# Mixing products as 32x32 matmuls from compact tables, the tables' low parts subtracted on VectorE

**Trace summary.** One profiled execution on the slowest core, in us unless ns is written; L12 is line 12 of the kernel. 1 busy time (PEld: TensorE's weight loads), 2 busy tenths in 40 slices (PEclk: granted clock), 3 DMA queues, 4 the chain that ended last, 5 costly groups with the idle time before them and its releaser, 6 DMA issues. The chain is left out here.

```text
span 8068.9 us, 207185 instructions
## 1 busy us (share of the span) xinstructions
PE 6328.6 (78%) x84432; PEld 5372.9 (67%) x84432; DVE 6224.1 (77%) x13065; ACT 3156.2 (39%) x4505; POOL 1733.1 (21%) x675
## 2 busy tenths in 40 slices
PE   0028888888888888886187778778777599999999
PEld 0027777777777777775166666566666378888888
DVE  8957777777777777777999999999999845555555
ACT  0024444444444444442044444444444333333333
POOL 4612222222222222220033333333333100000000
PEclk9989999999999999998588788778888799999999
DMA  8845555555555555552022323232232166666665
GB/s 343 334 56 100 100 100 100 100 100 100 100 99 100 97 99 99 100 103 51 32 106 115 118 106 127 106 124 109 115 118 114 69 174 173 168 168 172 168 169 151
DMA packets 925196, 1004.86 MB, mean 125 GB/s; under 512 B 65070, under 2 KB 903342, under 8 KB 903470
## 3 DMA queue, kind: packets, MB, share of 16 engines
q1 hardware_dynamic: 924334, 992.40, 46.4%
HBM read 587.44 MB, written 404.82 MB: 123 GB/s over the span
## 5 line engine op out<-in xcount | busy, mean ns | idle before, releaser
L1452 PEld LDWEIGHTS psX<-HL,SB 128*128 128x128 f16 x24384 | 1016.8, 114 | 598.9 <-issue 558.6
L1452 PE MATMUL psX<-HL,SB 128*128 128x64 f16 x24384 | 1043.1, 217 | 370.8 <-DVE SB L1285 354.6
L844 PE MATMUL psV<-ws,X 128*128 128x96 f16 x24768 | 1115.1, 210 | 234.3 <-issue 121.2
L844 PEld LDWEIGHTS psV<-ws,X 128*128 128x128 f16 x24768 | 1104.7, 100 | 243.6 <-issue 126.5
L803 POOL TENSOR_TENSOR X<-raw_x,X 128x2048 f16<-128x2048 f32 x192 | 683.7, 3561 | 2526.2 <-ACT raw_x L922 2526.2
L1285 DVE COPY SB<-Sc 32x2048 f16<-32x2048 f16 x1024 | 1210.7, 1182 | 15.7 <-ACT Sc L1352 5.0
L1335 ACT ACTIVATE HL<-D 128x1024 f16<-128x1024 f32 x256 | 518.5, 2026 | 1361.6 <-PE psX L1452 1229.1
L1388 POOL TENSOR_TENSOR D<-D,stdp 128x1024 f32<-128x1024 f32 x256 | 545.4, 2130 | 1535.2 <-DVE HL L1275 1535.2
L934 ACT ACTIVATE halves<-psV 128x480 f32<-128x480 f32 (+2 forms) x544 | 312.6, 575 | 1302.5 <-PE psV L844 847.5
L859 PE MATMUL psV<-const,U 128*128 128x128 f32 x4096 | 553.0, 297 | 143.8 <-DVE U L712 117.9
L859 PEld LDWEIGHTS psV<-const,U 128*128 128x128 f32 x4096 | 535.5, 212 | 184.6 <-DVE U L712 122.4
(11 more groups left out here) (277 smaller groups left out, 9821.5 us busy)
## 6 DMA issues: line engine op xcount, KB each, us to landing
raw_x<-in_x SPq DMA_DIRECT2D x1248, 128.0 KB, 5.0
x_in<-in_x SPq DMA_DIRECT2D x32, 4096.0 KB, 12.8
coef<-U SPq DMA_DIRECT2D x128, 1024.0 KB, 8.9
D<-coef SPq DMA_DIRECT2D x64, 2048.0 KB, 12.5
coef<-D SPq DMA_DIRECT2D x64, 2048.0 KB, 7.9
G<-coef SPq DMA_DIRECT2D x128, 1024.0 KB, 10.7
out<-O SPq DMA_DIRECT2D x128, 1024.0 KB, 4.5
raw_x<-in_x SPq DMA_DIRECT2D x160, 48.0 KB, 1.8
```

The lines of the kernel that those rows point to most:

```text
L844: mm = pe.matmul(out[:, (j - j0) * NO:(j - j0 + 1) * NO], Xs[xr][:, j, h * P + dx:h * P + dx + P], ws[wr][:, dx], start=(t + dx == 0), sto ...
L1452: mm = pe.matmul(acc[:, :, b], S[:, p, 2 * (HEADS * (f % 2) + b) + q], moving[r][:, 1 - q:3 - q, b], start=(q + t == 0), stop=(q + t == 3))
```

**Starting point.**

| | before |
|---|---|
| median time | 8062.51 us |
| the profiled execution's own time | 8070.65 us |
| its span in the trace | 8068.9 us |
| granted TensorE clock, mean | 0.902 |
| TensorE matmul busy | 6328.6 us (78%), 84432 instructions |
| TensorE weight loads busy | 5372.9 us (67%), 84432 instructions |
| VectorE busy | 6224.1 us (77%), 13065 instructions |
| ScalarE busy | 3156.2 us (39%) |
| GpSimd busy | 1733.1 us (21%) |

**Task.**

```python
x = x + _L0_conv_ref(_gn(x), ...)
...
alpha = jnp.fft.fft2(x, axes=(-2, -1))
A = 1.0 / (omega1[:, None, None, None] - weights_pole1[None])
Bm = 1.0 / (omega2[:, None, None, None] - weights_pole2[None])
S = jnp.einsum('ikpq,oikp,xikq->oxik', weights_residue, A, Bm)
output_residue1 = jnp.einsum('biox,oxik->bkox', alpha, S)
...
x1 = jnp.fft.ifft2(output_residue1, s=(Ny, Nx), axes=(-2, -1)).real
```

**Change tried.**

`SB`, the copies onto its diagonal and the negated identity go. Each product of a 128x128 block-diagonal tile becomes four products of 32x32 tiles, taken from `Sc` as it stands: partitions a to a+32 of the data times 32 columns of `Sc` into partitions a to a+32 of PSUM, for a = 0, 32, 64, 96, one after the other. The low part of the tables is now one VectorE operation for each bank, PSUM minus the high part, written as float16 (`table_low`); ScalarE makes the high part alone. VectorE does `table_low` of the unit ahead after the first half's `low`.

```diff
-            def spread(U, u, x):
-
-                dve.wait_ge(s_low, 4 + 4 * U + 4)
-                dve.wait_ge(mixed, 4 * U + 2 * x + 2)
-                for a in range(4):
-                    ins = dve.tensor_copy(SB[x][32 * a:32 * a + 32, :, :, 32 * a:32 * a + 32],
-                                          Sc[u % 2][32 * a:32 * a + 32, :, UB * x:UB * (x + 1), :])
-                ins.then_inc(s_spread, 1)
+            def table_low(U, u):
+
+                for f in range(4):
+                    m0 = 16 * (f // 2) + 8 * (f % 2)
+                    high, rest = (Sc[u % 2][:, part, :, m0:m0 + 8] for part in range(2))
+                    dve.wait_ge(s_high, 4 * U + f + 1)
+                    dve.tensor_tensor(rest, psG[:, f].rearrange("p (k n) -> p n k", k=8), high, ALU.subtract).then_inc(s_low, 1)
...
                         if not end:
                             low(*nxt, x)
-                            spread(NU * g + u + 1, u + 1, x)
+                            if x == 0:
+                                table_low(NU * g + u + 1, u + 1)
...
-                    empty(U + 1, u + 1, 0)
+                    empty(U + 1, u + 1)
                     high(*nxt, 0)
-                    empty(U + 1, u + 1, 1)
                     high(*nxt, 1)
...
-            def rest(U, u):
-
-                for f in range(4):
-                    m0 = 16 * (f // 2) + 8 * (f % 2)
-                    pe.wait_ge(s_high, 4 * U + f + 1)
-                    pe.matmul(psG[:, f], minus_ident[:], Sc[u % 2][:, 0, :, m0:m0 + 8].rearrange("p n k -> p k n"),
-                              start=False, stop=True, skip_group_check=True).then_inc(s_rest, 1)
-
             def products(g, s, u, x):
 
                 U = NU * g + u
-                pe.wait_ge(s_spread, 4 + 2 * U + x + 1)
+                pe.wait_ge(s_low, 4 + 4 * U + 4)
                 pe.wait_ge(h_ok, 2 * U + x + 1)
-                hl, S = high_low[x], SB[x]
+                S = Sc[u % 2][:, :, UB * x:UB * (x + 1)]
+                terms = ((0, 0), (0, 1), (1, 0))
                 for f in (2 * x, 2 * x + 1):
                     pe.wait_ge(out_ok, 4 * U + f + 1)
+                    pe.sem_inc(tiles_free, 1)
...
                         for q in range(2):
                             for t, (p, r) in enumerate(terms):
-                                mm = pe.matmul(acc[:, :, b], S[:, p, 2 * (HEADS * (f % 2) + b) + q], moving[r][:, 1 - q:3 - q, b],
-                                               start=(q + t == 0), stop=(q + t == 3))
+                                for a in range(0, P, 32):
+                                    w = S[a:a + 32, p, 2 * (HEADS * (f % 2) + b) + q]
...
+                                    mm = pe.matmul(acc[a:a + 32, :, b], w, moving[r][a:a + 32, 1 - q:3 - q, b],
+                                                   start=(q + t == 0), stop=(q + t == 3))
...
                     if not end:
                         coefficients(*nxt)
                     products(g, s, u, 0)
-                    if not end:
-                        rest(U + 1, u + 1)
                     products(g, s, u, 1)
```

More of the change, by code:

```diff
@@ L1179, in mixing_phase @@
         Sc = [sb16(f"Sc{r}", [P, 2, 2 * UB, 32]) for r in range(2)]
-        SB = [sb16(f"SB{r}", [P, 2, UB, P]) for r in range(2)]
         bd = [sb16(f"bd{r}", [P, 2, 2, C, P]) for r in range(2)]
         back_g = sb("back_g", [P, 2, NU])
-        ident, minus_ident = sb("ident2", [P, P]), sb16("minus_ident", [P, P])
         psG = ctx.enter_context(nc.psum_tensor("psG2", [P, 4, 512], F32))
@@ L1188, in mixing_phase @@
         d_stored = [sem(f"d_stored{r}") for r in range(4)]
[L1189 to L1192, removed]
+        bd_ok, band_half, back_ok, lifted = (
+            sem(x) for x in ("bd_ok", "band_half", "back_ok", "lifted"))
+        s_filled, s_high, s_low = (sem(x) for x in ("s_filled", "s_high", "s_low"))
+        h_high, h_low, h_ok, raw_ok, mixed, out_ok, rows_ready, tiles_free = (sem(x) for x in ("h_high", "h_low", "h_ok", "raw_ok", "mixed", "out_ok", "rows_ready", "tiles_free"))
         block = ctx.enter_context(nc.Block())
@@ L1205, in _ @@
         def _(sp):
-            sp.dma_start(ident[:], io["const"][:, CONST["ident"][0]:CONST["ident"][1]]).then_inc(ident_in, 16)
             def rows(g, h):
@@ L1238, in _ @@
         def _(dve):
[L1239 to L1243, removed]
             dve.sem_inc(out_ok, 4)
@@ L1246, in _ @@
             dve.sem_inc(d_stored[3], 16)
-            dve.sem_inc(cleared, 1)
-            dve.wait_ge(cleared, 3)
             def twins(g, s):
@@ L1292, in finish @@
                 dve.wait_ge(raw_ok, 2 * U + f // 2 + 1)
-                dve.wait_ge(mixed, 4 + 4 * U + f + 1)
+                dve.wait_ge(mixed, 8 + 4 * U + f + 1)
                 if u == 0 and f == 0:
@@ L1304, in _ @@
             low(0, 0, 0, 1)
-            spread(0, 0, 0)
-            spread(0, 0, 1)
+            table_low(0, 0)
             def body(g, s, last):
@@ L1333, in high, with empty @@
                     act.wait_ge(d_in[2 * s + u // 2], loaded(g, s))
-                act.wait_ge(mixed, 4 * (NU * g + u) + 2 * x + 2)
+                act.wait_ge(mixed, 4 + 4 * (NU * g + u) + 2 * x + 2)
                 act.activation(high_low[x][:, 0, :, 1:3].rearrange("p q c n -> p q (c n)"), half_block(g, s, u, x).rearrange("p n l -> p l n"), ACT.Identity,
                                scale=H_SCALE).then_inc(h_high, 1)
-            def columns(u, f, part):
-                m0 = 16 * (f // 2) + 8 * (f % 2)
-                return Sc[u % 2][:, part, :, m0:m0 + 8]
-            def empty(U, u, part):
+            def empty(U, u):
+                act.wait_ge(mixed, 4 + 4 * U)
                 for f in range(4):
[L1346 to L1352, removed]
+                    m0 = 16 * (f // 2) + 8 * (f % 2)
+                    act.wait_ge(s_filled, 4 + 4 * U + f + 1)
+                    act.activation(Sc[u % 2][:, 0, :, m0:m0 + 8], psG[:, f].rearrange("p (k n) -> p n k", k=8), ACT.Identity).then_inc(s_high, 1)
             high(0, 0, 0, 0)
             high(0, 0, 0, 1)
-            for part in range(2):
-                empty(0, 0, part)
+            empty(0, 0)
             def body(g, s, last):
@@ L1373, in _ @@
         def _(pool):
-            pool.sem_inc(mixed, 4)
+            pool.sem_inc(mixed, 8)
             pool.sem_inc(s_filled, 4)
@@ L1406, in _ @@
         def _(pe):
-            pe.wait_ge(ident_ok, 1)
             def coefficients(g, s, u):
@@ L1436, in products @@
                 pe.wait_ge(h_ok, 2 * U + x + 1)
-                hl, S = high_low[x], SB[x]
+                S = Sc[u % 2][:, :, UB * x:UB * (x + 1)]
+                terms = ((0, 0), (0, 1), (1, 0))
                 for f in (2 * x, 2 * x + 1):
                     pe.wait_ge(out_ok, 4 * U + f + 1)
+                    pe.sem_inc(tiles_free, 1)
                     acc = psX[:, f].rearrange("p (c b n) -> p c b n", c=2, b=HEADS)
-                    moving = [hl[:, r, f % 2].rearrange("p c (b n) -> p c b n", n=B) for r in range(2)]
+                    moving = [high_low[x][:, r, f % 2].rearrange("p c (b n) -> p c b n", n=B) for r in range(2)]
@@ L1442, in products @@
                     for b in range(HEADS):
[L1443 to L1449, removed]
+                        lone = u == 0 and f == 0 and b == 0
@@ L1450, in products @@
                         for q in range(2):
                             for t, (p, r) in enumerate(terms):
-                                mm = pe.matmul(acc[:, :, b], S[:, p, 2 * (HEADS * (f % 2) + b) + q], moving[r][:, 1 - q:3 - q, b],
-                                               start=(q + t == 0), stop=(q + t == 3))
+                                for a in range(0, P, 32):
+                                    w = S[a:a + 32, p, 2 * (HEADS * (f % 2) + b) + q]
+                                    if lone:
+                                        pe.matmul(acc[a:a + 32, q, 0], w, moving[r][a:a + 32, 1 + q, 0], start=(t == 0), stop=(t == 2))
+                                        continue
+                                    mm = pe.matmul(acc[a:a + 32, :, b], w, moving[r][a:a + 32, 1 - q:3 - q, b],
+                                                   start=(q + t == 0), stop=(q + t == 3))
@@ L1454, in products @@
                     mm.then_inc(mixed, 1)
             coefficients(0, 0, 0)
-            rest(0, 0)
             def body(g, s, last):
```

**Predicted.** VectorE was taken to bind before, a loop after: coefficients 4 us, half the products 4.5, cast to subtractions 7.5, so 16 us a unit, 2.7 less. Over 128 units that saves about 345 us, giving 7720 us, range 7480 to 8850.

**Outcome.** The edit cost 15.7% of the run time.

The kernel became slower: 9327.15 us (median of 4 runs, 9324.5 to 9333.56) against 8062.91 us before (median of 4 runs), a ratio of 1.1569 with a 95% interval of 1.1549 to 1.159, or 1264 us more. The profiled execution took 9333.56 us, with a span of 9331.7 us; its mean granted clock is 0.808 where it was 0.902.

What follows compares the result with a forecast made beforehand.

Steps and rivals of the forecast that it cites:

- VectorE binds before and no longer after: Mixing stage: VectorE sets the pace at 2171 of 2220 us; without the copies a loop across engines binds instead.
- a subtraction: Table low part on VectorE: 128x512 from PSUM, put at 0.75 us each, four a unit, about 2.8 us.
- VectorE's share of a unit: VectorE's need per mixing unit after the change, about 12 us, against a unit of about 18.7 us before.
- the low part with its two sign turns: VectorE's step between the cast of the next data and the table subtractions, put at about 2.5 us.
- The forecast loop: Mixing stage, per unit: coefficients, first half of the products, cast, low part, table subtractions; 16 us.
- the four tiles of a product stream side by side: TensorE's products: four 32x32 tiles run concurrently, 45 ns for the four where one matmul took 31 to 55.
- the 4.5 us for a half of the products: TensorE's first half of a unit's products: 96 matmuls become 384, estimated at 45 ns for each four.
- The sum: Loop total per unit: coefficients 4 us, half of the products 4.5, cast to subtractions about 7.5; 16 us.
- The rival: TensorE's four tiles go one after another at 31 ns: 26.6 us a unit, about 9070 us; slower had chance 0.40.
- The stated range: Whole kernel time: 7480 to 8850 us around the predicted 7720 us.

**Why the prediction was wrong.**

The main cause of the outcome, 9327 us where 7720 was forecast and 8063 was before: TensorE gets its instructions in blocks of 256, and the change gave it nearly three times as many instructions in the mixing stage. In the steady mixing stage a unit has 864 matmuls with their weight loads instead of 292. TensorE's busy time of a unit hardly changed, 14.7 us before and 15.2 after; its waiting that no other engine ends went from 0.8 to 13.3 us, while the waits for VectorE, 3.1 us a unit before (299 us in 97 units), all but vanished. A unit went from 18.6 to 28.5 us, and 128 units of that make up the 1264 us. The sign of it is a run of 128 matmuls, a gap behind it, and one 16 KB packet on the instruction queue for each run: the packet sets out 1.15 us after the run's start, takes 1.00 us, and the next run starts 1.39 us after it has landed (medians). Two runs show it as the cause: with the same instructions but 0.375 of the products' columns the time stayed, at 9381 us, and the gaps took up what the matmuls gave back; with half as many product instructions of 64 columns each (two 64x64 tiles instead of four 32x32) it fell to 7940 us.

- **That VectorE binds before and no longer after was right.** It was busy 2171 of 2220 us and is busy 1077; a subtraction was put at 0.75 us and took 0.68. VectorE's share of a unit was put at about 12 us and was 13.8: the low part with its two sign turns, put at about 2.5 us, took 4.0 (1.92, 0.28 and 1.81). The forecast loop had this term 1.5 us too short, but that did not decide the outcome.
- **That the four tiles of a product stream side by side was right.** 45 ns for the four was forecast; within a run they took 34 ns at the high clock and 53 at the low one, where one full matmul took 29 and 53. The Trainium skill ("TensorE: Matmul & The Clock Gate", Part 3) has matmuls on different row groups run concurrently, and the trace agrees.
- **The step that failed** is the 4.5 us for a half of the products. It took the rate of a run for the rate of the stage. A half is 384 matmuls, three blocks, and blocks came 3.73 us apart (median), so some 11 us; the two halves of a unit took 21.9 us (median). The sum had terms for what each engine does with its instructions and none for their arrival. The trace of before held the hint. Its coefficients, 96 full matmuls, were split by a gap marked "issue" in 12 of 97 units, each time ended 1.2 to 1.5 us after an instruction packet had landed, and its instruction queue already brought a packet every 7.1 us. One such unit, before:

```profile
4613.09 0.73 PE L1420 MATMUL psG<-T,bd 128*128 128x64 f16 x19 [2.85 <-issue]
4616.24 4.29 PE L1420 MATMUL psG<-T,bd 128*128 128x64 f16 x77 [2.42 <-issue]
```

- **The rival had nearly the time and not the reason.** It put the other side at 9070 us, with tiles one after another at 31 ns, so that TensorE would be busy for 26.6 us a unit. TensorE is busy for 15.2 us and idle for 13.3. The stated range ended at 8850 us and left even this rival's time out. The difference matters for what one does next: under the rival, fewer columns would have helped, and they did not.
- **The low clock is a companion, not the cause.** The granted clock in the stage fell from 0.81 to 0.60. But a run of 128 that went through quickly (under 1.35 us) was followed by the next one 3.63 us after its start, and one that went through slowly (over 1.8 us) 3.72 us after it (medians, no data transfer in the gap): 0.6 us less within a run gave back 0.1 us. With fewer columns the run shrank from 1.89 to 1.27 us, and the time did not. Why the clock fell is not shown. Gaps alone do not account for it: with full tiles and each product cut in four, TensorE waited for only 3.0 of 31.4 us a unit, and the clock was 0.59.
- **The two halves of the change go opposite ways.** With the tiles alone, the low part still by the identity product, the kernel took 9559 us: the subtraction on VectorE is worth 232 us beside the tiles, which cost 1498 (one run).

The forecast loop was 16 us. With two 64x64 tiles, a unit took 17.6 us, 5.3 of them still waiting for instructions. What the loop would be with instructions always at hand was not measured.

**What to carry to other kernels.**

Count TensorE's instructions as well as its columns. In this kernel blocks of 128 matmul and weight-load pairs came 3.73 us apart in the median and never less than 3.29, so that a pair has to keep TensorE busy for some 26 to 29 ns on average (an estimate, 3.29 and 3.73 us by 128). The 32x32 pairs, side by side at 8.5 or 13 ns each, undercut this, and the array's concurrency was not collected. Where a timeline shows runs of 128 matmuls with "issue" gaps, cut instructions and not work: here larger tiles helped, and shorter matmuls only made longer gaps. More columns for each weight load would cut instructions too; no run tried it.

**What the runs showed of the hardware that was not expected.**

- Instruction delivery can bind for long. Its packets of 16 KB were all that moved between 5649 and 5668 us in the kernel after, 4 GB/s, and still they came only every 3.5 us: it is no lack of DMA bandwidth in that stretch. Of the 3.71 us from run to run (median) the packet's own move takes 1.00; what the engine does in the 1.15 us before it and the 1.39 us behind it stays open.
- The longest gaps, 4 to 6.7 us, came with data transfers: all 32 of them between 4400 and 6200 us had data packets in them, and the data held the 16 DMA engines for 99% of the gap (median). They make up 174 of the 836 us that TensorE waited without a releaser. No run moved the transfers, so what they cost in all is not shown.
- The Trainium skill ("Runtime: NRT & Kernel Launch", section "Instruction fetch mechanics") says that an engine's instructions are refilled in 16 KiB blocks of 256, and that the cost of crossing a block is mostly hidden. The trace agrees on the blocks, with 128 pairs to a packet of 16.4 KB; on the cost it does not, with 13.3 us of 28.5 a unit spent waiting.
- For full tiles the time does not fall with the columns: at the low clock a pair with 16 columns took 27 ns, where one with 64 took 53, half the time for a quarter of the columns. Four 32x32 pairs with 64 columns took 53 ns at that clock.
